# Experts written out as one pipeline of 24 blocks, with TensorE's branch behind two full-width W1 steps

**Profiler page.** The page is one execution under the profiler, slowest core; times in us unless marked ns, Lnnn a source line. Parts: engine busy times, 40 slices in busy tenths (PEclk is TensorE's granted clock), DMA queues, the critical chain, the costliest instruction groups (busy, mean ns, idle before and its releaser), DMA issues.

```text
span 2362.9 us, 32573 instructions
## 1 busy us (share of the span) xinstructions
PE 2108.3 (89%) x11976; PEld 1864.8 (79%) x11977; DVE 1001.1 (42%) x2199; ACT 687.1 (29%) x1672; POOL 511.7 (22%) x551
## 2 busy tenths in 40 slices
PE   4998999889992899899899979989997998998997
PEld 3877877787771789798789869878886887987896
DVE  5666665666666334233322433331233344324221
ACT  3543453463341213212211321221122133123110
POOL 2443453354344011111010101100110110110100
PEclk9999999999995899999999989999998999999999
DMA  4122022112103214213310321240133124123111
GB/s 143 39 77 77 16 60 76 40 36 76 47 14 125 98 27 120 77 26 80 104 35 6 105 79 40 45 121 32 27 80 104 40 69 115 39 45 104 40 14 14
DMA packets 95540, 148.57 MB, mean 63 GB/s; under 512 B 7920, under 2 KB 49312, under 8 KB 95376
## 3 DMA queue, kind: packets, MB, share of 16 engines
q1 hardware_dynamic: 79632, 109.36, 14.3%
q0 software_dynamic: 15744, 36.71, 8.8%
HBM read 110.66 MB, written 35.39 MB: 62 GB/s over the span
## 4 chain that ended last, share of the span: by engine, by line
PE 62%; issue 4%; DVE 1%; ACT 0%; DMA 0%; POOL 0%; POOLq 0%; DVEq 0%; ACTq 0%
PE psH L1412 31%; PE psY L1412 29%; PE psX L1425 1%; PE psI L1454 1%; DMA xg<-xn_rows,gid_next 0%; DVE onehot L1307 0%; ACT w_hi L939 0%; ACT xgT_hi L1260 0%; DVE xgT_lo L1290 0%; POOL out_dram L1231 0%; DVE moves L1299 0%; POOL xg L1222 0%; POOLq L1154 0%; DVE ys L1341 0%; DVE eq_t L1295 0%
## 5 line engine op out<-in xcount | busy, mean ns | idle before, releaser
L1348 DVE SCALAR_TENSOR_TENSOR hT_lo<-psH,hT_hi 128x384 fp32r<-128x384 f32 (+1 forms) x384 | 209.9, 547 | 939.1 <-ACT hT_hi L1266 939.0
L1412 PE MATMUL psH<-xgT_hi,w_hi 128*128 128x384 f32 (+2 forms) x1536 | 495.4, 323 | 92.2 <-issue 92.2
L1266 ACT ACTIVATE hT_hi<-psH 128x384 fp32r<-128x384 f32 (+1 forms) x384 | 185.4, 483 | 1108.5 <-PE psH L1412 1108.4
L1412 PE MATMUL psH<-xgT_lo,w_hi 128*128 128x384 f32 (+2 forms) x1536 | 490.5, 319 | 3.5 <-issue 3.5
L1412 PE MATMUL psH<-xgT_hi,w_lo 128*128 128x384 f32 (+2 forms) x1536 | 490.5, 319 | 1.6 <-issue 1.6
L1412 PEld LDWEIGHTS psH<-xgT_hi,w_hi 128*128 128x128 f32 x1536 | 300.9, 196 | 118.2 <-issue 103.1
L1412 PE MATMUL psY<-w_hi,hT_hi 128*128 128x512 f32 (+1 forms) x992 | 392.6, 396 | 0.0
L1412 PE MATMUL psY<-w_lo,hT_hi 128*128 128x512 f32 (+1 forms) x992 | 391.6, 395 | 0.0
L1412 PE MATMUL psY<-w_hi,hT_lo 128*128 128x512 f32 (+1 forms) x992 | 391.1, 394 | 0.0
L1412 PEld LDWEIGHTS psH<-xgT_lo,w_hi 128*128 128x128 f32 x1536 | 300.8, 196 | 18.0 <-issue 5.1
L1412 PEld LDWEIGHTS psH<-xgT_hi,w_lo 128*128 128x128 f32 x1536 | 300.3, 195 | 0.0
(11 more groups left out here) (192 smaller groups left out, 2962.8 us busy)
## 6 DMA issues: line engine op xcount, KB each, us to landing
stage<-in_L_ffn_W_dram SPq DMA_DIRECT2D x128, 512.0 KB, 4.2
x_sb<-in_x_dram SPq DMA_DIRECT2D x8, 896.0 KB, 8.2
x_res<-in_x_dram SPq DMA_DIRECT2D x8, 896.0 KB, 5.8
out_dram<-x_res SPq DMA_DIRECT2D x8, 896.0 KB, 4.8
xn_rows<-xn SPq DMA_DIRECT2D x8, 896.0 KB, 4.7
c_sb<-in_ctx_dram SPq DMA_DIRECT2D x16, 375.0 KB
out_dram<-zrow SPq DMA_DIRECT2D x9, 256.0 KB, 4.4
out_dram<-ys,sid_now POOLq DMA_INDIRECT x72, 5.2
```

Of the source, the lines that this page charges most:

```text
L1266: nc.scalar.activation(hT[0][:, f % 2, 0:cols(k)], psH[f % 2][:, 0:cols(k)], ACT.Relu).then_inc(h_hi, 1)
L1348: nc.vector.scalar_tensor_tensor(out=hT[1][:, f % 2, 0:n], in0=psH[f % 2][:, 0:n], scalar=0.0, in1=f32(hT[0][:, f % 2, 0:n]), op0=ALU.max, ...
L1412: mm = nc.tensor.matmul(out, stationary(a, c), moving(b, c), start=first and c == chunks[0] and j == 0, stop=last and c == chunks[-1] and ...
```

**Old kernel.**

| what | before |
|---|---|
| median time (3 runs, 2360.76 to 2361.67) | 2361.15 us |
| span of the profiled execution | 2362.9 us |
| TensorE matmul busy | 2108.3 us (89%) |
| VectorE, ScalarE busy | 1001.1, 687.1 us |
| idle TensorE before the first W1 matmul of experts 1 to 7 | 7.82, 8.86, 14.84, 9.11, 13.97, 9.62, 6.33 us |
| instruction fetch over the span (queue q8) | 2.31 MB |

**Task.**

```
x = x + xattn(layernorm(x), ctx, mask)                 # x: 16 x 224 x 512
x = x + ffn(layernorm(x))

def ffn(x, Wr, W1, W2):                                # 3584 tokens, 8 experts, F = 2048
    probs = softmax(x @ Wr); topk_probs, topk_experts = top_k(probs, 2)
    cap = 1120
    for e in range(8):
        mask = topk_experts == e
        g, idx = top_k(where(any(mask), gate, -inf), cap)      # g is 0 where there is no token
        h = relu(x[idx] @ W1[e]) @ W2[e]                       # 1120 x 512 -> 2048 -> 512
        y = y.at[idx].add(g[:, None] * h)
```

**Modification.** The 24 blocks are written out, on all engines, with n = 3e + k. Each block's rows are transposed and split in steps 8 to 11 of the block before it, into one of two buffers. TensorE runs steps 0 and 1 of `hidden` with all columns before it branches, and the last `output` behind the branch with all three tiles; the register load stands between `hidden` step 0 of the next block and that last `output`. VectorE takes a block's result out of the banks after step 0 of the next block, and GpSimd stores tile by tile. The one-hot tables for the slot lists are made in eight groups of four instead of four of eight. Some routing tables lie in the memory of `xg` and `ys`, and slot lists alternate between two buffers instead of being copied. The core of the diff:

```diff
 TILES = ((0, 1, 8), (2, 3, 7), (4, 5, 6))
+NBLOCKS = E * NBLK
+GROUP = 4
+GROUPS = NT // GROUP
+SLOT_STEPS = 5
+TURN_AT = 8
 
...
+        xT = [[sb(f"xgT{i}_{k}", [128, DCH, BLK * 128], F32R) for k in ("hi", "lo")] for i in range(2)]
...
+        def turned(n, f):
+
+            return f - TURN_AT if n + 1 < NBLOCKS and 0 <= f - TURN_AT < DCH else None
...
-            split_x(0, 0)
-            expert(0, True)
-            with act.Fori(1, E - 1) as e:
-                expert(e, True)
-            expert(E - 1, False)
+            for c in range(DCH):
+                split_x(0, c)
+            for n in range(NBLOCKS):
+                m = cols(n % NBLK)
+                for f in range(FCH):
+                    act.wait_ge(h_mm, FCH * n + f + 1)
+                    nc.scalar.activation(hT[0][:, f % 2, 0:m], psH[f % 2][:, 0:m], ACT.Relu).then_inc(h_hi, 1)
+                    c = turned(n, f)
+                    if c is not None:
+                        split_x(n + 1, c)
+                    r = refresh(n, f)
+                    if r:
+                        if n and r[2]:
+
+                            act.wait_ge(y_mm, FCH * n + f - 1)
+                        for j in (r[2], r[2] + 1):
+                            split_pair_hi(act, nc, T, r[0], r[1], j)
 
         @block.vector
         def _(dve):
-            def split_x(n, k):
-                for c in range(DCH):
-                    dve.wait_ge(x_hi, DCH * n + c + 1)
-                    nc.vector.tensor_tensor(xT[1][:, c, 0:cols(k)], psX[c % 2][:, 0:cols(k)], f32(xT[0][:, c, 0:cols(k)]),
-                                            ALU.subtract).then_inc(x_lo, 1)
+            def split_x(n, c):
+                m = cols(n % NBLK)
+                dve.wait_ge(x_hi, DCH * n + c + 1)
+                nc.vector.tensor_tensor(xT[n % 2][1][:, c, 0:m], psX[c % 2][:, 0:m], f32(xT[n % 2][0][:, c, 0:m]),
+                                        ALU.subtract).then_inc(x_lo, 1)
+
+            def slot_tiles(e):
+
+                if e:
+                    dve.wait_ge(moves_done, e)
+                nc.vector.tensor_tensor(eq_t[:], T["iota_t"][:].unsqueeze(1).to_broadcast([R, NT, CAPT]),
+                                        T["slot_tile"][:, e, :].unsqueeze(2).to_broadcast([R, NT, CAPT]),
+                                        ALU.is_equal).then_inc(eq_done, 1)
 
             def slot_moves(e):
 
-                nc.vector.tensor_tensor(eq_t[:], T["iota_t"][:].unsqueeze(1).to_broadcast([R, NT, CAPT]),
-                                        T["slot_tile"][:, bass.ds(e, 1), :].rearrange("p o t -> p (o t)").unsqueeze(2)
-                                        .to_broadcast([R, NT, CAPT]), ALU.is_equal).then_inc(eq_done, 1)
                 dve.wait_ge(eq_done, e + 1)
+                if e:
+                    dve.wait_ge(slot_mm, GROUPS * e)
                 nc.vector.tensor_tensor(moves[:], eq_t[:].unsqueeze(3).to_broadcast([R, NT, CAPT, 4]),
-                                        T["vals"][:, bass.ds(e, 1), :, :].rearrange("p o t v -> p (o t) v").unsqueeze(2)
-                                        .to_broadcast([R, NT, CAPT, 4]), ALU.mult).then_inc(moves_done, 1)
+                                        T["vals"][:, e, :, :].unsqueeze(2).to_broadcast([R, NT, CAPT, 4]),
+                                        ALU.mult).then_inc(moves_done, 1)
 
             def slot_onehot(e, q):
 
-                if q >= 2:
-                    dve.wait_ge(slot_mm, 4 * e + q - 1)
-                nc.vector.tensor_tensor(onehot[:, q % 2], T["iota"][:].unsqueeze(1).to_broadcast([R, QUART, 128]),
-                                        T["slot_row"][:, bass.ds(e, 1), q * QUART:(q + 1) * QUART]
-                                        .rearrange("p o t -> p (o t)").unsqueeze(2).to_broadcast([R, QUART, 128]),
+                if GROUPS * e + q >= 2:
+                    dve.wait_ge(slot_mm, GROUPS * e + q - 1)
+                nc.vector.tensor_tensor(onehot[:, q % 2], T["iota"][:].unsqueeze(1).to_broadcast([R, GROUP, 128]),
+                                        T["slot_row"][:, e, q * GROUP:(q + 1) * GROUP].unsqueeze(2).to_broadcast([R, GROUP, 128]),
                                         ALU.is_equal).then_inc(onehot_done, 1)
 
             def slot_ids(e):
@@ -1314,56 +1313,38 @@
                     ins.then_inc(slot_step, 1)
                     dve.wait_ge(slot_step, SLOT_STEPS * e + at)
 
-                dve.wait_ge(slot_mm, 4 * e + 4)
+                dve.wait_ge(slot_mm, GROUPS * (e + 1))
+                if e >= 2:
+
+                    dve.wait_ge(scattered, 16 * CAPT * (e - 1))
                 then(nc.vector.tensor_copy(slot[:], psI[:, 0:CAPT * 4].rearrange("p (a v) -> p a v", v=4)), 1)
-                nc.vector.tensor_copy(gid[0][:], slot[:, :, 0])
-                nc.vector.tensor_tensor(gate[0][:], slot[:, :, 1], slot[:, :, 2], ALU.add)
+                nc.vector.tensor_copy(gid[e % 2][:], slot[:, :, 0])
+                nc.vector.tensor_tensor(gate[e % 2][:], slot[:, :, 1], slot[:, :, 2], ALU.add)
                 then(nc.vector.tensor_tensor(gsum[:, 0, :], slot[:, :, 3], T["dump"][:], ALU.mult), 2)
                 then(nc.vector.tensor_tensor(gsum[:, 1, :], T["dump"][:], gsum[:, 0, :], ALU.subtract), 3)
                 then(nc.vector.tensor_tensor(gsum[:, 2, :], gsum[:, 1, :], slot[:, :, 0], ALU.add), 4)
-                then(nc.vector.tensor_copy(sid[0][:], gsum[:, 2, :]), 5)
-                nc.vector.tensor_copy(slot[:, :, 0], slot[:, :, 3]).then_inc(slots_next, 1)
-
-            def slots_take_over(e):
-
-                dve.wait_ge(slots_next, e + 1)
-                wait_unless_first(dve, scattered, 16 * CAPT * e)
-                nc.vector.tensor_copy(gid[1][:], gid[0][:])
-                nc.vector.tensor_copy(sid[1][:], sid[0][:])
-                nc.vector.tensor_copy(gate[1][:], gate[0][:]).then_inc(slots_now, 1)
-
-            def y_out(e, k):
-                dve.wait_ge(y_mm, STEPS * e + FCH * (k + 1))
-                dve.wait_ge(slots_now, e + 1)
-                wait_unless_first(dve, scattered, 16 * (CAPT * e + BLK * k))
+                then(nc.vector.tensor_copy(sid[e % 2][:], gsum[:, 2, :]), 5)
+                nc.vector.tensor_copy(slot[:, :, 0], slot[:, :, 3]).then_inc(slots_ready, 1)
+
+            def y_out(n):
+                e, k = divmod(n, NBLK)
+                dve.wait_ge(y_mm, FCH * (n + 1))
+                if n:
+                    dve.wait_ge(scattered, 16 * BLK * n)
                 for t in range(BLK):
-                    n, c = tile_rows(k, t), TILES[k][t]
-                    nc.vector.tensor_scalar(ys[0:n, t, :], psY[t][0:n, :], gate[1][0:n, c:c + 1], None, ALU.mult).then_inc(y_done, 1)
-
-            def expert(e, nxt):
-                for k in range(NBLK):
-                    for f in range(FCH):
-                        n = cols(k)
-                        dve.wait_ge(h_hi, STEPS * e + FCH * k + f + 1)
-                        nc.vector.scalar_tensor_tensor(out=hT[1][:, f % 2, 0:n], in0=psH[f % 2][:, 0:n], scalar=0.0,
-                                                       in1=f32(hT[0][:, f % 2, 0:n]), op0=ALU.max, op1=ALU.subtract).then_inc(h_lo, 1)
-                        r = refresh(e, k, f)
-                        if r and (k == 0 or nxt):
-                            for j in (r[1], r[1] + 1):
-                                split_pair_lo(nc.vector, T, e if k == 0 else e + 1, r[0], j)
-                        if k == 0 and f == 8:
-                            slots_take_over(e)
-                        if k == 1 and nxt:
-                            if f == 1:
-                                slot_moves(e + 1)
-                            if f in (3, 5, 7, 9):
-                                slot_onehot(e + 1, (f - 3) // 2)
-                            if f == 12:
-                                slot_ids(e + 1)
-                    if k < NBLK - 1 or nxt:
-                        split_x(NBLK * e + k + 1, (k + 1) % NBLK)
-                    y_out(e, k)
-
+                    m, c = tile_rows(k, t), TILES[k][t]
+                    nc.vector.tensor_scalar(ys[0:m, t, :], psY[t][0:m, :], gate[e % 2][0:m, c:c + 1], None, ALU.mult).then_inc(y_done, 1)
+
+            def next_slots(e, f):
+
+                if f == 1:
+                    slot_tiles(e)
+                if f == 2:
+                    slot_moves(e)
+                if 3 <= f < 3 + GROUPS:
+                    slot_onehot(e, f - 3)
+                if f == 3 + GROUPS + 2:
+                    slot_ids(e)
 
             nc.vector.tensor_tensor_scan(flat(before[:]), flat(T["not_first"][:]), flat(T["keep"][:]), 0.0,
                                          ALU.mult, ALU.add).then_inc(prep, 1)
@@ -1390,19 +1371,36 @@
             dve.wait_ge(prep, 6)
             nc.vector.tensor_scalar(T["slot_row"][:], before[:], -1.0, None, ALU.add).then_inc(prep, 1)
             dve.wait_ge(prep, 7)
+            slot_tiles(0)
```

(223 more changed lines are left out.)

11 lines of the change are left out of this document (2 added, 9 removed).

**Effect.** The kernel now needs 3.8% less time.

| | before | changed |
|---|---|---|
| median of four runs | 2361.41 us | 2274.28 us (2272.24 to 2275.90) |
| ratio, 95% interval | | 0.9623 [0.9609, 0.9637] |
| span of the profiled execution | 2362.9 us | 2270.4 us |

The account below looks back on a forecast made before the run. TensorE's own stream was taken to bound the expert stage, other engines having slack. 2361 - 56 (expert gaps) - 9 (slow products) + 18 (added work) = 2314 us, raised to 2321 for new branch gaps; range 2298 to 2343.

Parts of the forecast that it names:

- The step that failed: Register load moved ahead of W2 work in TensorE's stream: counted as nothing, because the branch itself stays, 23 times.
- 7 us for new gaps: At the branch, beside the register load's gap: a possible gap of its own, 23 times some 0.3 us, taking 2314 to 2321.
- The seven gaps between experts: TensorE idle between experts, 70.6 us: with the expert loop removed, each shrinks to 1 to 3 us, 56 us less.
- The slow pace behind gaps: The next 24 W1 products after a gap run slowly; some 9 us of this go with the long gaps.
- The added work: Ten two-tile blocks run two W1 steps and one W2 step full: at most 2.0 us per block, 18 us in all.
- The transposes: Row transposes move into steps eight to eleven with their cost unchanged; VectorE has room there.
- The way to slower: Far code fetched at every branch of the longer program, 5 us 23 times, giving about 2400 us; slower had chance 0.05.

**Why the prediction was wrong.**

The forecast was faster, 2321 us with a range of 2298 to 2343; the median is 2274.28 us, 87 us faster where 40 were forecast. The direction and the place (idle TensorE between blocks that waits for no other engine) were right. By the two traces, 92.5 us apart in span:

- **Main cause: TensorE's idle in the expert stage fell from 95.9 to 12.1 us, and putting the branch behind queued full-width products was worth more of it than the missing loop.** TensorE was waiting for its own instructions to be fetched after jumps (below). With the old kernel only written out, the idle was 63.2 us and the time 0.9845 of before. Written out and transposing ahead, but with the branch at the block's start, it was 54.2 us and 0.978. With the branch behind one or two W1 steps it was 12 us, and 0.960 and 0.962. The shares, 33, 9 and 42 us, hold for this order; no run kept the loop and moved the branch.
- **The step that failed: "I count nothing for that, because the branch itself stays, 23 times inside the stream."** Outside the seven boundaries between experts I forecast no saving and then added 7 us for new gaps; the traces show 25.3 us before and 3.7 after, 21.6 us saved. That is 28.6 us of the error. I took a branch for a fixed price, to be paid wherever it stands. It is a wait for code, which comes only with a jump that is taken and shows only as far as no products are queued ahead of it.
- The seven gaps between experts were forecast to fall by 56 us, from 70.6 to about 2 us each; they fell by 62.2, to 8.4 in all. The size was near, the reason was not: I put them down to the loop, but writing it out took only 26.7 us of them. In the written-out kernel with transposes ahead and the branch at the block's start, 32.5 of the other 43.9 us were left, and moving the branch took 24 of these.
- The slow pace behind gaps was sized at 9 us, 1.3 us for each long gap; 17.3 us went. By distances between starts, the products behind the seven long gaps lost 13 us. Four gaps of 2.15 to 3.25 us lost some 1.6 us each, and those I left out: behind the one of 2.17 us, 24 products took 4.63 us where 2.88 is the full pace at their width of 256, and about 16 of them ran at half clock.
- The added work was forecast at 18 us and is 18.1.
- The transposes were forecast at unchanged cost; in their new place, among the W1 and W2 products of steps 8 to 11, they take 22.7 us instead of 27.4. Not in the sum were 3.3 us of an earlier start and 1.5 us of a shorter tail.
- The way to slower, 5 us at each branch of the longer program, did not come: even with the branch at the block's start, 17 gaps from 1000 us on made 43.1 us.

**What the wait is.** With the two bodies (the code for three tiles and the code for two) exchanged in memory, the gap from a three-tile to a two-tile block went from 6.2 to 7.0 us to 0, and the opposite one from 0 to 6.8 to 7.1. So it goes by jumps taken, in the written-out kernels with the branch at the block's start: none leaves no idle time (load and branch included), one leaves 0.9 to 1.6 us between two three-tile blocks and 2.2 to 2.8 between two two-tile blocks, two with no product between them leave 6.2 to 7.1, and in the old kernel the loop's jump back added some 5 us. In the gap of 14.84 us, the kernel before also fetched instructions, as the queues of that stretch show (packets, MB, share of 16 engines):

```profile
q0 software_dynamic: 432, 0.79, 42.2%
q1 hardware_dynamic: 174, 0.32, 5.7%
q8 instruction: 5, 0.08, 3.4%
```

Five fetches of 16 KB stand there, at a place where one jump goes over a body, one back to the loop's start and one over the next body. With the loop written out, the gap at the same boundary is 8.47 us and holds three:

```profile
q8 instruction: 3, 0.05, 3.1%
```

Where a three-tile block meets its like, the jump back makes it three fetches against one.

In the written-out kernel with the branch at the block's start, the trace has a fetch between 3 us before the last W2 product and the next block's first product at every boundary with one jump, three at each of the four with two jumps, and none at the five without a jump. For example, in the 4 us before the first product of a three-tile block behind a three-tile one, and of a three-tile block behind a two-tile one (no jump; no packet of any queue):

```profile
q8 instruction: 1, 0.02, 1.5%
...
DMA packets 0, 0.00 MB, mean 0 GB/s; under 512 B 0, under 2 KB 0, under 8 KB 0
```

The Trainium skill, page "Runtime: NRT & Kernel Launch", section "Instruction fetch mechanics", says that a taken branch out of the prefetched window "forces a DMA fetch of the target page before execution can continue". The fetches in the trace and the exchanged bodies agree with it; the durations are this case's own.

The smaller and the larger single gap are not shown to be prices of a shorter and a longer jump. With the branch at the block's start, in both orders of the bodies, a single jump's fetch starts 2.5 to 3.5 us before the first product of the next block, whichever body it leads over. But between three-tile blocks it starts 0.9 to 1.7 us before the last W2 product, and between two-tile blocks, whose last step has six W2 matmuls and not nine, from 0.3 us before to 0.2 us behind it. More of the same wait lies under products.

**Why products ahead of the branch hide it.** The fetches didn't go away. In the changed kernel one still starts 2.5 to 2.9 us before the first W1 product of each of the 13 blocks that follow a three-tile one, and one 2.5 to 3.2 us before the first product behind the branch in each of the ten two-tile blocks. The idle time is 0 to 0.7 us at the first kind (two gaps of 2.0 and 1.6 us stand further inside a first W1 step); at the second it is 0 in five of the ten and 0.4 to 2.1 us in the others, some of it put down to VectorE. In the 4 us before the first product of block 12 (three tiles after three), one fetch runs while the products follow each other with no gap:

```profile
q8 instruction: 1, 0.02, 1.5%
...
1537.61 0.40 PE L1410 MATMUL psY<-w_hi,hT_lo 128*128 128x512 f32 x1
1537.85 0.32 PE L1410 MATMUL psH<-xgT_hi,w_hi 128*128 128x352 f32 x1
```

So the fetch runs beneath queued products. That it can start earlier because the last wait that TensorE's sequencer has to make now lies further ahead of the jump is argued, not shown. In the changed kernel the jump at the end of a block and the one at the start of the next also have two W1 steps and a W2 step between them. No run took these two apart. Nor is it known why the written-out old kernel still had 3.9 to 4.3 us between experts where a block met its like, against 1.2 to 2.7 with transposes ahead.

**What to carry to other kernels.**

An idle time with nothing to wait for at a block's start is to be sorted by the jumps that were taken before it, not by its place in the algorithm, and the instruction queue of the profile shows whether a fetch goes with it. If the jump can't be avoided, put the branch behind work that both paths share, even if one path then does more than it needs: here 18 us of extra products bought 42 us of idle and 8 us of slow pace. Find the least cover by trying, since half of the W1 cover here was paid for nothing, and try both orders of the bodies: exchanging them here moved the longest gap from four boundaries to five and raised the idle by 11 us.

**What the runs showed of the hardware.**

- A register load and a branch that isn't taken cost no visible idle of TensorE (0 at five boundaries, and at four others with the bodies exchanged), and moving the load behind one more W2 and one more W1 step changed nothing (0.9619 against 0.9623).
- Two jumps with nothing between them left 6.2 to 7.1 us idle, more than twice the dearer single one (2.2 to 2.8).
- A jump fetches 16 KB of instructions even when no idle time shows; from the start of that fetch to the first product behind a single jump it took 2.5 to 3.5 us at the block boundaries of the kernels with the branch at the block's start.
- A gap of 2.17 us was already followed by a dozen and more matmuls at half clock: 24 products of a two-tile block in 4.63 us where 2.88 is the full pace. It isn't so each time: with the branch at the block's start, gaps of 2.69 and 2.58 us were followed at full clock.
